# Attention and experts on one core: routing operands in PSUM, swapped banks, and a ones column written by ScalarE

## The chip, the cores and the metric

One core of a Trainium2 chip runs the whole program. The metric is the device time in microseconds of an execution. The kernel before took 220.68 us, the median of three runs (220.25 to 222.1).

## The reference

`x` is 32 sequences of 64 tokens with 128 channels, the context has the same shape. Two residual steps follow each other. The second one is where the routing stands that the change rewrites.

```
x = x + xattn(layernorm(x), ctx)          # 16 heads of 8 channels, rotary on q and k, softmax
x = x + ffn(layernorm(x))
# ffn: 16 experts of 64 hidden units, and one shared gated layer of 128 units
scores = softmax(xf @ gate_w.T);  orig = scores;  scores = scores + gate_b
group_scores = sum of the two largest of each group of 4 experts
keep the two groups with the largest group_scores, -inf elsewhere
idx = the two largest experts of what is kept;  weights = orig at idx
y = sum over the two of weight * (silu(x We1 + be1) * (x We3 + be3)) We2 + be2
z = silu(x ws1 + bs1) * (x ws3 + bs3) @ ws2 + bs2
result = y + z
```

## The kernel before

The 2048 tokens are 16 tiles of 128 rows (two sequences each), in 4 groups of 4 tiles. Every engine runs one list of operations, written out as a loop over steps `s`: the table `LAG` gives each kind of operation a lag, and operation `i` of a kind is issued in step `lag + i`. In a step the kinds come in the order in which the loop of that engine names them. Engines meet through semaphores alone, and an engine works through its list strictly in order.

**Projection stage.** `project(i)` multiplies the context and `x` of a tile into one of four PSUM banks (q, k and the values). VectorE's `rotate(i)` (L811 to L815) applies the rotary factors, `hi_values` (L824) and `lo_values` (L832) store the values as a float16 and its rounding error (`Vh`, `Vl`, each with rows of 9: 8 channels and a ninth column). GpSimd adds the rotated halves (L503) and computes rounding errors (L512, L514), ScalarE makes the high parts (L624), TensorE transposes them (L1064), ScalarE stores the stacks (L610). `rotate` of a group needs the group's standard deviations: VectorE's `norm_stats(g)` (L793, L796), for which the rows of `x` must have landed, then GpSimd's `deviations(g)` (L494, L496). In VectorE's order of a step `rotate` and `hi_values` come ahead of `norm_stats` of the next group, and `lo_values` behind it.

The ninth column of `Vh` is one where row and sequence belong together, so that the product with the probabilities also gives the sum of the softmax. Before, VectorE zeroes that column of `Vh` and `Vl` (L773, L774) ahead of everything else, then GpSimd writes the ones (L527), and `hi_values(0)` and `lo_values(0)` wait for these. VectorE then zeroes `ex` (L775) and three quarters of one slot of `QM` (L783), and the fourth quarter in step 2. ScalarE zeroes the other two slots.

**Attention stage.** Per tile: TensorE's scores (L1108), ScalarE's exponentials (L655) and their high part (L663), GpSimd's rounding error of the probabilities (L546, 128x1024), TensorE's products with the values into bank 4 (L1127 to L1129, the middle one with `Vl`), VectorE's reciprocal and division (L851, L861), then the projection, the second layer norm (L868 on VectorE, L551 to L556 on GpSimd, L682 on ScalarE), the transpose and its rounding error `x2l` (L882), and the logits of the router (bank 4, copied to `lgs` by L875).

**Routing.** `ROUTE` gives three rounds, over group 0, over group 1, and over groups 2 and 3 together (128x64 elements in the first two, 128x128 in the third). A round has six parts, `route(r, 0)` to `route(r, 5)`, put into the steps 35 to 38, 39 to 42 and 47 to 52, with ScalarE's exponential (L694) between the parts 0 and 1. Each VectorE operation of a round waits for the one ahead of it, except the sums of part 2. Part 0 is L910 and L911 (maximum of the logits, subtraction), part 1 L914 to L917 (softmax and bias), part 2 L922 to L925 (sums of pairs and their maximum), part 3 L932 to L941 (which groups stay), part 4 and 5 twice L948 to L952 (the largest), L956, L960 and L961 (the weights `cc`). All operands lie in SBUF: `gt0` to `gt6`, `gs`, `tt`, `lgs`.

**Expert stage.** 36 units: 4 chunks of 512 tokens, each with the shared layer first and then 8 pairs of experts. A unit is `up` (six products, banks 0 to 3), ScalarE's silu (L705), VectorE's `gated` (L973, and L980 with the weights `W` that came back from DRAM through a DMA), ScalarE's high part `Gh` (L714), GpSimd's rounding error `Gl` (L564, 128x512), and `down` (three products) into bank 6 for even chunks and 7 for odd ones. The chunk's weights come from `turn_c` (L1238) and `store_cT` (L721), and ScalarE's silu and exponential need different tables, loaded in between (1.28 us each). `up` lies at step 41 and later, so rounds 1 and 2 run between units. At the end of a chunk come a product with the bias (L1231), `store_y` (L731), `turn_out` (L1246) and `residual` (L990).

## Time and profile before

| what | value |
|---|---|
| median of three runs | 220.68 us (220.25 to 222.1) |
| the profiled execution | 219.78 us, its span 218.0 us |
| granted TensorE clock, mean | 0.922 |
| busy: TensorE, weight loads | 177.7 us (82%), 140.1 us (64%) |
| busy: VectorE, ScalarE, GpSimd | 163.9 us (75%), 140.9 us (65%), 137.1 us (63%) |
| chain that ended last | TensorE 33%, GpSimd 25%, VectorE 20%, issue 10%, DMA 4%, ScalarE 3% |

"Busy" is an average over stages with different limits, so it says little about one operation. The chain that ended last is followed back from the last instruction: at each point, it names what the next instruction had waited for, or the instruction ahead of it on its engine. "Issue" is time in which an engine waited for nothing that the profile shows. In lists of groups, a line number is followed by the engine, the operation, output<-inputs and their shapes. In lists in order of time, consecutive instructions of one line are joined, and the idle time ahead of an entry stands in brackets with what ended it. PE is TensorE, PEld its weight loads, DVE VectorE, ACT ScalarE, POOL GpSimd, SPq the queue that issues DMAs. The granted clock is a share of TensorE's full 2.4 GHz.

### The profile page before, as it was taken

Reading aid. Unit: us, or ns where it says so; the run is one execution under the profiler, and the core shown is the slowest. Engines: PE = TensorE matmul, PEld = TensorE weight load, DVE = VectorE, ACT = ScalarE, POOL = GpSimd, SP = SyncE. Lnnn points to the kernel's source line nnn. Section 1 sums busy time; section 2 is a strip of 40 time slices with the busy share of each in tenths; the row PEclk is TensorE's granted clock in tenths of the full one; section 3 lists DMA queues with packets and bytes.
Section 4 is the critical chain, followed back from the end, with each engine's and each line's share of the span. In section 5 each row is a group of like instructions: output and inputs, shape, how many; then the busy total and the mean of one; then the engine's idle time right before and its main releaser. Section 6 shows DMA issues by size and latency. Waiting matters only on the chain.

```text
span 218.0 us, 4639 instructions
## 1 busy us (share of the span) xinstructions
PE 177.7 (82%) x1538; PEld 140.1 (64%) x1538; DVE 163.9 (75%) x459; ACT 140.9 (65%) x265; POOL 137.1 (63%) x167
## 2 busy tenths in 40 slices
PE   2923998967897977776578799987989999999971
PEld 1923997946565755565567577855578768786840
DVE  1869899996797997559888895989986476655741
ACT  8425589976897999989235654864356465655531
POOL 4046979999499899999934245444256464556460
PEclk9995599996999999999655999997999999999997
DMA  5995046615024000000000423105121453055401
GB/s 153 256 357 219 2 134 87 99 20 84 1 41 67 4 1 5 2 3 0 5 0 6 141 68 131 50 20 182 49 83 64 137 176 127 8 165 176 139 2 48
DMA packets 29383, 18.04 MB, mean 83 GB/s; under 512 B 18912, under 2 KB 24048, under 8 KB 29360
## 3 DMA queue, kind: packets, MB, share of 16 engines
q1 hardware_dynamic: 29360, 17.75, 29.9%
q8 instruction: 12, 0.20, 0.4%
q14 instruction: 11, 0.09, 0.2%
HBM read 14.40 MB, written 1.18 MB: 71 GB/s over the span
## 4 chain that ended last, share of the span: by engine, by line
PE 33%; POOL 25%; DVE 20%; issue 10%; DMA 4%; ACT 3%; SPq 1%; POOLq 1%; DVEq 0%; ACTq 0%
PE ps L1185 9%; PE ps L1186 8%; PE ps L1187 8%; POOL shared L546 8%; POOL rs L503 5%; POOL ex L514 3%; POOL ex L512 3%; DVE G L980 2%; POOL rstd L553 2%; DVE ps L973 2%; DMA QM<-stacks 2%; POOL rstd L496 2%; DVE yt L861 2%; DMA W<-c_rows 1%; PE ps L1081 1%
## 5 line engine op out<-in xcount | busy, mean ns | idle before, releaser
L564 POOL TENSOR_TENSOR Gl<-G,Gh 128x512 fp32r<-128x512 f32 x36 | 46.5, 1293 | 46.0 <-ACT Gh L714 28.1
L705 ACT ACTIVATE sil<-ps,pb 128x512 f32<-128x512 f32 x36 | 24.7, 687 | 21.9 <-PE ps L1187 21.6
L546 POOL TENSOR_TENSOR shared<-shared 128x1024 f16<-128x1024 f32 x16 | 34.1, 2134 | 3.2 <-ACT shared L663 3.1
L973 DVE SCALAR_TENSOR_TENSOR ps<-ps,pb,sil 128x512 f32<-128x512 f32 x32 | 24.2, 756 | 15.6 <-POOL Gl L564 8.9
L714 ACT CAST Gh<-G 128x512 fp32r<-128x512 f32 x36 | 22.1, 615 | 14.5 <-DVE G L980 11.1
L980 DVE TENSOR_TENSOR G<-ps,W 128x512 f32<-128x512 f32 x32 | 22.1, 692 | 4.1 <-DMA W<-c_rows 2.9
L842 DVE TENSOR_REDUCE mx<-ps 128x8 f32<-128x512 f32 x32 | 20.9, 688 | 4.2 <-PE ps L1081 3.8
L610 ACT COPY stacks<-ps 128x1024 f16<-128x1024 f16 x16 | 16.2, 1011 | 6.2 <-PE ps L1064 6.2
L655 ACT ACTIVATE shared<-ps 128x512 f32<-128x512 f32 x32 | 17.7, 596 | 3.4 <-POOL shared L546 1.6
L624 ACT CAST ex<-rs 128x256 f16<-128x256 f32 x32 | 11.4, 406 | 9.5 <-POOL rs L503 9.5
L1185 PE MATMUL ps<-x2h,w3h 128*128 128x512 f32 x36 | 15.1, 420 | 3.0 <-DVE G L973 2.1
L663 ACT CAST shared<-shared 128x1024 f16<-128x1024 f32 x16 | 16.7, 1045 | 0.5
L1049 PE MATMUL ps<-pa,cT 128*128 128x256 f32 x32 | 12.6, 483 | 5.4 <-DVE Vl L832 3.9
L1064 PE MATMUL ps<-ident,ex 128*128 128x128 f16 x128 | 11.4, 241 | 6.4 <-POOL ex L514 6.4
L1185 PE MATMUL ps<-x2h,w1h 128*128 128x512 f32 x36 | 16.1, 448 | 0.0
L861 DVE TENSOR_TENSOR yt<-ps,rsum 64x64 f32<-64x64 f32 x64 | 14.2, 222 | 2.2 <-DVE rsum L851 0.2
L1185 PE MATMUL ps<-Gh,w2h 128*128 128x512 f32 x36 | 14.7, 409 | 1.4 <-POOL Gl L564 1.4
L503 POOL TENSOR_TENSOR rs<-rt 128x256 f32<-128x256 f32 x16 | 11.6, 727 | 6.0 <-DVE rt L815 5.4
L1081 PE MATMUL ps<-stacks,QM 128*128 128x64 f16 x256 | 13.0, 198 | 2.1 <-DMA QM<-stacks 1.4
L1186 PE MATMUL ps<-x2l,w1h 128*128 128x512 f32 x36 | 14.7, 407 | 0.0
L1187 PE MATMUL ps<-x2h,w1l 128*128 128x512 f32 x36 | 14.6, 405 | 0.0
L1186 PE MATMUL ps<-Gl,w2h 128*128 128x512 f32 x36 | 14.4, 399 | 0.0
(132 smaller groups left out, 521.1 us busy)
## 6 DMA issues: line engine op xcount, KB each, us to landing
W<-c_rows SPq DMA_DIRECT2D x64, 128.0 KB, 2.9
QM<-stacks SPq DMA_DIRECT2D x16, 128.0 KB, 3.8
shared<-in_w SPq DMA_DIRECT2D x3, 576.0 KB, 8.3
cT<-in_cT SPq DMA_DIRECT2D x3, 384.0 KB, 6.3
xs<-in_x SPq DMA_DIRECT2D x4, 256.0 KB, 7.4
out<-ob SPq DMA_DIRECT2D x4, 256.0 KB, 3.0
xT<-in_xT SPq DMA_DIRECT2D x3, 256.0 KB, 7.1
cT<-in_cT SPq DMA_DIRECT2D x2, 192.0 KB, 3.9
```

What stands on the lines that cost most here:

```text
L503: g_.tensor_tensor(rs[:, i % 3], rt[:, i % 2, 0], rt[:, i % 2, 1], ALU.add).then_inc(rs_ready, 1)
L546: g_.tensor_tensor(Pl[:, i % 2], P32[:, i % 2], Ph[:, i % RP], ALU.subtract).then_inc(pl_ready, 1)
L564: g_.tensor_tensor(Gl[:, u % 2], G32[:, u % 2], Gh[:, u % 3].bitcast(F32), ALU.subtract) \
L705: a_.activation(sil[:, u % 2], bank(pair_of(u)[0]), ACT.Silu, bias=pb[:, B_B1 + j:B_B1 + j + 1]) \
L714: a_.copy(Gh[:, u % 3], G32[:, u % 2]).then_inc(gh_ready, 1)
L842: v_.tensor_reduce(dst, bank(6 + b).rearrange("p (s r k) -> p s r k", s=NS, r=2), X, ALU.max) \
L861: v_.tensor_tensor(dst[:, :, h2], o[rows, :, b, h2, 0:D], rr.unsqueeze(2).broadcast_to([S, NP, D]), ALU.mult) \
L973: v_.scalar_tensor_tensor(out=G32[:, u % 2] if j == JE else h3, in0=h3, scalar=pb[:, B_B3 + j:B_B3 + j + 1], in1=sil[:, u % 2], op0=ALU.ad ...
L980: v_.tensor_tensor(G32[:, u % 2], h3, W[:, v % WR], ALU.mult).then_inc(G_ready, 1)
L1185: t_.matmul(o, wh[n][:, w], mh, start=start, stop=False)
L1186: t_.matmul(o, wh[n][:, w], ml, start=False, stop=False)
L1187: return t_.matmul(o, wl[n][:, w], mh, start=False, stop=stop)
```

## The change

- **Routing.** Each round uses one PSUM bank, 6 for the rounds 0 and 1 and 4 for round 2, as a scratch area of three 128-column tiles and some small ones. Of every routing operation with two tensors, one is now read from PSUM, with one exception: the subtraction of the maximum (part 0) still reads `lgs` and `tt0` from SBUF and only writes PSUM. For that, the score and the group maxima are computed twice, once into SBUF and once into PSUM, so a round has 30 operations in place of 28. ScalarE's exponential works in place in PSUM.
- **Banks.** `down` writes chunks 0 and 2 into bank 7 and chunks 1 and 3 into bank 6, and its first unit of chunk 0 waits until bank 7's former users are done.
- **The ones column.** Two ScalarE copies in step 5 write it, from two columns of 0 and 1 that come with the first constants. The two memsets of VectorE and two of GpSimd go. `Vl` loses its ninth column and is contiguous, and the product with it covers 32 of the 36 columns.
- **QM.** VectorE zeroes two quarters at the start, the third in step 3 and the fourth in step 4.
- **Steps.** The table of lags becomes a table of the steps themselves. Apart from the entries for QM on VectorE and the ones column, it gives each operation the step that it had.

```diff
-ROUTE_STEPS = 28
+ROUTE_STEPS = 30
+ROUTE_BANK = [6, 6, 4]
...
-A_WK, A_WV, A_WQ, A_M, A_COS, A_SIN, A_ID = 0, 128, 256, 384, 512, 640, 768
-A_Q, A_T, A_N = 256, 512, 896
+A_WK, A_WV, A_WQ, A_M, A_MK, A_COS, A_SIN, A_ID = 0, 128, 256, 384, 512, 514, 642, 770
+A_Q, A_T, A_N = 256, 514, 898
...
-LAG = {
...
+AT = {
...
+    "exp_logits": (36, 40, 48),
+    "route0": (35, 39, 47),
+    "route1": (36, 40, 48),
+    "route2": (37, 41, 50),
+    "route3": (37, 41, 50),
+    "route4": (38, 42, 52),
+    "route5": (38, 42, 52),
+    "zero_qm_act": (2, 3),
+    "zero_qm_dve": (3, 4),
+    "ones_column": (5,),
...
-        Vl_all = sb("Vl", [P, T * BT * H * VW], F16)
-        Vh, Vl = (v[:].rearrange("p (t b h w) -> p t b h w", b=BT, h=H, w=VW) for v in (Vh_all, Vl_all))
+        Vl = sb("Vl", [P, T, BT, H, D], F16)
+        Vh = Vh_all[:].rearrange("p (t b h w) -> p t b h w", b=BT, h=H, w=VW)
...
-            for b in range(BT):
-                if b == 0:
-                    pool.wait_ge(vh_zero, 1)
-                else:
-                    pool.wait_ge(vh_zero, 1 + b)
-                g_.memset(Vh[S * b:S * b + S, :, b, :, D], 1.0).then_inc(vh_zero, 1)
-            pool.wait_ge(vh_zero, 1 + BT)
...
+            def ones_column():
+
+                act.wait_ge(loaded_q, 16)
+                for b in range(BT):
+                    mine = pa[:, A_MK + b:A_MK + b + 1].unsqueeze(2).broadcast_to([P, T, H])
+                    a_.copy(Vh[:, :, b, :, D], mine).then_inc(vh_ones, 1)
...
-                a_.activation(gt[1][:, 0:n], gt[0][:, 0:n], ACT.Exp).then_inc(route_exp, 1)
+                lg = bank(ROUTE_BANK[r])[:, 0:n * E]
+                a_.activation(lg, lg, ACT.Exp).then_inc(route_exp, 1)
...
-                a_.activation(yo[:, n % 2], bank(6 + n % 2), ACT.Identity, bias=pb[:, B_S2:B_S2 + 1]) \
+                a_.activation(yo[:, n % 2], bank(7 - n % 2), ACT.Identity, bias=pb[:, B_S2:B_S2 + 1]) \
...
-            v_.memset(Vh[:, :, :, :, D], 0.0).then_inc(vh_zero, 1)
-            v_.memset(Vl[:, :, :, :, D], 0.0).then_inc(vl_zero, 1)
...
-            for z in range(ZP - 1):
+            for z in range(2):
...
-                v_.tensor_tensor(Vl[:, i, :, :, 0:D], src, Vh[:, i, :, :, 0:D], ALU.subtract).then_inc(vl_ready, 1)
+                v_.tensor_tensor(Vl[:, i], src, Vh[:, i, :, :, 0:D], ALU.subtract).then_inc(vl_ready, 1)
...
             def route(r, part):
 
                 g0, ng = ROUTE[r]
                 n = TG * ng
+                tiles = slice(TG * g0, TG * g0 + n)
                 full = [P, n, E]
+                sq = [P, n, NG, NG]
                 g_t = [a[:, 0:n] for a in gt]
                 t_t = [a[:, 0:n] for a in tt]
-                g_s = [a[:, 0:n * NG] for a in gs]
-                prob, score, kept = g_t[2], g_t[3], g_t[4]
+                best = gs[0][:, 0:n * NG].rearrange("p (t g) -> p t g", g=NG)
+                score, kept = g_t[3], g_t[4]
+
+                def of_psum(at, w):
+                    return bank(ROUTE_BANK[r])[:, at:at + n * w].rearrange("p (t e) -> p t e", e=w)
+
+                lg = lgs[:, tiles]
+                pa_, prob, pc_ = (of_psum(RT * E * m, E) for m in range(3))
+                q1, q2 = of_psum(RT * E * 3, NG), of_psum(RT * (E * 3 + NG), NG)
+                q4, q5 = (bank(ROUTE_BANK[r])[:, at:at + n] for at in (RT * (E * 3 + NG), RT * (E * 3 + NG + 1)))
                 if part == 0:
                     assert steps[0] == route_base[r]
-                    lg = lgs[:, TG * g0:TG * g0 + n]
                     dve.wait_ge(log_read, g0 + ng)
                     step(v_.tensor_reduce(t_t[0], lg, X, ALU.max))
-                    step(v_.tensor_tensor(g_t[0], lg, over(t_t[0], full, 2), ALU.subtract))
+                    step(v_.tensor_tensor(pa_, lg, over(t_t[0], full, 2), ALU.subtract))
                 if part == 1:
                     dve.wait_ge(route_exp, r + 1)
-                    step(v_.tensor_reduce(t_t[1], g_t[1], X, ALU.add))
+                    step(v_.tensor_reduce(t_t[1], pa_, X, ALU.add))
                     step(v_.reciprocal(t_t[2], t_t[1]))
-                    step(v_.tensor_tensor(prob, g_t[1], over(t_t[2], full, 2), ALU.mult))
-                    step(v_.tensor_tensor(score, prob, over(gb, full, 1), ALU.add))
+                    step(v_.tensor_tensor(prob, pa_, over(t_t[2], full, 2), ALU.mult))
+                    step(v_.tensor_tensor(score, prob, over(gb, full, 1), ALU.add), then_wait=False)
+                    step(v_.tensor_tensor(pa_, prob, over(gb, full, 1), ALU.add))
 
                 if part == 2:
                     s4 = score.rearrange("p t (g k) -> p (t g) k", k=GE)
+                    z4 = pa_.rearrange("p t (g k) -> p (t g) k", k=GE)
                     p6 = sums[:, 0:n * NG]
-                    step(v_.tensor_tensor(p6[:, :, 0:3], s4[:, :, 0:3], s4[:, :, 1:4], ALU.add), then_wait=False)
-                    step(v_.tensor_tensor(p6[:, :, 3:5], s4[:, :, 0:2], s4[:, :, 2:4], ALU.add), then_wait=False)
-                    step(v_.tensor_tensor(p6[:, :, 5:6], s4[:, :, 0:1], s4[:, :, 3:4], ALU.add))
-                    step(v_.tensor_reduce(g_s[4], p6, X, ALU.max))
+                    step(v_.tensor_tensor(p6[:, :, 0:3], z4[:, :, 0:3], s4[:, :, 1:4], ALU.add), then_wait=False)
+                    step(v_.tensor_tensor(p6[:, :, 3:5], z4[:, :, 0:2], s4[:, :, 2:4], ALU.add), then_wait=False)
+                    step(v_.tensor_tensor(p6[:, :, 5:6], z4[:, :, 0:1], s4[:, :, 3:4], ALU.add))
+                    step(v_.tensor_reduce(gs[0][:, 0:n * NG], p6, X, ALU.max), then_wait=False)
+                    step(v_.tensor_reduce(bank(ROUTE_BANK[r])[:, RT * E * 3:RT * E * 3 + n * NG], p6, X, ALU.max))
                 if part == 3:
 
-                    g4 = g_s[4].rearrange("p (t g) -> p t g", g=NG)
-                    sq = [P, n, NG, NG]
-                    other, own = over(g4, sq, 2), over(g4, sq, 3)
-                    sqv = [g_t[k].rearrange("p t (a b) -> p t a b", b=NG) for k in (4, 5)]
-                    step(v_.tensor_tensor(sqv[0], other, own, ALU.subtract))
-                    step(v_.scalar_tensor_tensor(out=g_t[5], in0=g_t[4], scalar=0.0, in1=over(below, full, 1),
+                    step(v_.tensor_tensor(pa_.rearrange("p t (a b) -> p t a b", b=NG), over(q1, sq, 2), over(best, sq, 3),
+                                          ALU.subtract))
+                    step(v_.scalar_tensor_tensor(out=g_t[5], in0=pa_, scalar=0.0, in1=over(below, full, 1),
                                                  op0=ALU.is_equal, op1=ALU.mult))
-                    step(v_.scalar_tensor_tensor(out=g_t[6], in0=g_t[4], scalar=0.0, in1=g_t[5],
+                    step(v_.scalar_tensor_tensor(out=g_t[6], in0=pa_, scalar=0.0, in1=g_t[5],
                                                  op0=ALU.is_gt, op1=ALU.add))
-                    step(v_.tensor_reduce(g_s[5].rearrange("p (t g) -> p t g", g=NG),
-                                          g_t[6].rearrange("p t (a b) -> p t a b", b=NG), X, ALU.add))
-
-                    step(v_.tensor_scalar(g_s[0], g_s[5], 1.5, -BIG, ALU.is_gt, ALU.mult))
+                    step(v_.tensor_reduce(q2, g_t[6].rearrange("p t (a b) -> p t a b", b=NG), X, ALU.add))
+
+                    step(v_.tensor_scalar(q1, q2, 1.5, -BIG, ALU.is_gt, ALU.mult))
                     step(v_.tensor_tensor(kept.rearrange("p t (g k) -> p t g k", k=GE),
                                           score.rearrange("p t (g k) -> p t g k", k=GE),
-                                          over(g_s[0].rearrange("p (t g) -> p t g", g=NG), [P, n, NG, GE], 3),
-                                          ALU.add))
-
-                def largest(src, sel, a, b, m1, m2):
-
-                    step(v_.tensor_reduce(m1, src, X, ALU.max))
-                    step(v_.tensor_tensor(a, src, over(m1, full, 2), ALU.is_equal))
-                    step(v_.tensor_tensor(b, a, over(rev, full, 1), ALU.mult))
-                    step(v_.tensor_reduce(m2, b, X, ALU.max))
-                    step(v_.tensor_tensor(sel, b, over(m2, full, 2), ALU.is_equal))
+                                          over(q1, [P, n, NG, GE], 3), ALU.add))
+
+                def largest(src, eq, sel):
+
+                    step(v_.tensor_reduce(q4, src, X, ALU.max))
+                    step(v_.tensor_tensor(eq, src, over(q4, full, 2), ALU.is_equal))
+                    step(v_.tensor_tensor(g_t[5], eq, over(rev, full, 1), ALU.mult))
+                    step(v_.tensor_reduce(q5, g_t[5], X, ALU.max))
+                    step(v_.tensor_tensor(sel, g_t[5], over(q5, full, 2), ALU.is_equal))
 
                 if part == 4:
-                    largest(kept, g_t[0], g_t[5], g_t[6], t_t[3], t_t[4])
-                    step(v_.scalar_tensor_tensor(out=g_t[1], in0=g_t[0], scalar=-BIGGER, in1=kept,
+                    largest(kept, pa_, pa_)
+                    step(v_.scalar_tensor_tensor(out=g_t[1], in0=pa_, scalar=-BIGGER, in1=kept,
                                                  op0=ALU.mult, op1=ALU.add))
                 if part == 5:
-                    largest(g_t[1], g_t[3], g_t[5], g_t[6], t_t[5], t_t[6])
-                    step(v_.tensor_tensor(g_t[5], g_t[0], g_t[3], ALU.add))
-                    v_.tensor_tensor(cc[:, TG * g0:TG * g0 + n], g_t[5], prob, ALU.mult).then_inc(cc_ready, ng)
+                    largest(g_t[1], pc_, g_t[2])
+                    step(v_.tensor_tensor(g_t[6], pa_, g_t[2], ALU.add))
+                    v_.tensor_tensor(cc[:, tiles], g_t[6], prob, ALU.mult).then_inc(cc_ready, ng)
...
+                    pe.wait_ge(vh_ones, BT)
...
-                    hi, lo = (v[:, i, :, 2 * n:2 * n + 2].rearrange("p b h w -> p b (h w)") for v in (Vh, Vl))
+                    hi = Vh[:, i, :, 2 * n:2 * n + 2].rearrange("p b h w -> p b (h w)")
+                    lo = Vl[:, i, :, 2 * n:2 * n + 2]
+                    part = o.rearrange("p (b h w) -> p b h w", b=BT, h=2)[:, :, :, 0:D]
                     t_.matmul(o, Ph[:, i % RP, c], hi, start=True, stop=False)
-                    t_.matmul(o, Ph[:, i % RP, c], lo, start=False, stop=False)
+                    t_.matmul(part, Ph[:, i % RP, c], lo, start=False, stop=False)
                     last = t_.matmul(o, Pl[:, i % 2, c], hi, start=False, stop=True)
...
-                    pe.wait_ge(mx_ready, BT * T)
+                    pe.wait_ge(mT_read, G)
+                    pe.wait_ge(x1_ready, T)
                 elif j == JE and n >= 2:
                     pe.wait_ge(yo_ready, n - 1)
                 if j == JE and n == 1:
-                    pe.wait_ge(mT_read, G)
-                    pe.wait_ge(x1_ready, T)
+                    pe.wait_ge(cc_ready, n + 1)
                 if j == 0:
                     pe.wait_ge(cT_ready, n + 1)
-                split(bank(6 + n % 2), 2, j, Gh[:, u % 3], Gl[:, u % 2],
+                split(bank(7 - n % 2), 2, j, Gh[:, u % 3], Gl[:, u % 2],
                       start=j == JE, stop=j == JE - 1) \
                     .then_inc(Y_part, 1)
...
+    own = np.kron(np.eye(BT, dtype=np.float32), np.ones((S, 1), np.float32))
```

## Rows read from the trace of the kernel before

**Rows 1.** The chain that ended last, 0 to 20: start, us, what.

```profile
3.10 1.79 issue
4.88 0.48 DVE Vl L774
...
14.53 0.78 DVE stat L793 x4
```

**Rows 2.** DMA issues at 2.59, then at 5.51: KB, us to landing.

```profile
xs<-in_x SPq DMA_DIRECT2D x1, 256.0 KB, 3.9
...
xs<-in_x SPq DMA_DIRECT2D x1, 256.0 KB, 7.4
```

**Rows 3.** By stretch: us, PE, PEld, DVE, ACT, POOL busy, clock, DMA, GB/s.

```profile
142.50:158.80 16.30, 13.52 (x45) 8.81 (x43) 15.41 (x33) 6.85 (x12) 6.44 (x5) 0.90 0.26 84
158.80:218.00 59.20, 53.33 (x232) 40.59 (x232) 33.87 (x48) 31.10 (x51) 30.95 (x24) 0.97 0.33 104
```

**Rows 4.** VectorE by line and form, 142.5 to 158.8: busy, mean ns, idle.

```profile
L950 DVE TENSOR_TENSOR gt<-gt,pb 128x128 f32<-128x128 f32 x2 | 1.6, 818 | 0.1
L952 DVE TENSOR_TENSOR gt<-gt,tt 128x128 f32<-128x128 f32 x2 | 1.3, 630 | 0.1
L932 DVE TENSOR_TENSOR gt<-gs 128x128 f32<-128x128 f32 x1 | 1.2, 1182 | 0.0
L949 DVE TENSOR_TENSOR gt<-gt,tt 128x128 f32<-128x128 f32 x2 | 0.8, 422 | 0.1
...
L925 DVE TENSOR_REDUCE gs<-sums 128x32 f32<-128x192 f32 x1 | 0.4, 352 | 0.0
...
L960 DVE TENSOR_TENSOR gt<-gt 128x128 f32<-128x128 f32 x1 | 0.3, 292 | 0.0
```

**Rows 5.** GpSimd in order of time: start, us, line, operation, count.

```profile
98.51 2.13 POOL L546 TENSOR_TENSOR shared<-shared 128x1024 f16<-128x1024 f32 x1
...
149.18 2.67 POOL L564 TENSOR_TENSOR Gl<-G,Gh 128x512 fp32r<-128x512 f32 x2 [3.18 <-ACT Gh L714]
155.22 1.29 POOL L564 TENSOR_TENSOR Gl<-G,Gh 128x512 fp32r<-128x512 f32 x1 [3.37 <-ACT Gh L714]
```

**Rows 6.** VectorE in order of time, 98 to 105.

```profile
98.38 0.98 DVE L861 TENSOR_TENSOR yt<-ps,rsum 64x64 f32<-64x64 f32 x4
...
99.65 1.06 DVE L911 TENSOR_TENSOR gt<-lgs,tt 128x64 f32<-128x64 f32 x1
...
103.27 0.85 DVE L916 TENSOR_TENSOR gt<-gt,tt 128x64 f32<-128x64 f32 x1
104.16 0.23 DVE L917 TENSOR_TENSOR gt<-gt,pb 128x64 f32<-128x64 f32 x1
```

**Rows 7.** The chain that ended last, at 126.

```profile
126.17 1.30 POOL Gl L564
```

**Rows 8.** VectorE by line and form, whole span.

```profile
L973 DVE SCALAR_TENSOR_TENSOR ps<-ps,pb,sil 128x512 f32<-128x512 f32 x32 | 24.2, 756 | 15.6 <-POOL Gl L564 8.9 <-ACT sil L705 6.6
...
L882 DVE TENSOR_TENSOR x2l<-ps,x2h 128x128 fp32r<-128x128 f32 x16 | 4.5, 283 | 0.8 <-ACT x2h L675 0.6
...
L851 DVE RECIPROCAL rsum<-ps 128x16 f32<-128x16 f32 x16 | 4.1, 253 | 3.5 <-PE ps L1129 3.4
...
L973 DVE SCALAR_TENSOR_TENSOR G<-ps,pb,sil 128x512 f32<-128x512 f32 x4 | 3.0, 752 | 2.2 <-ACT sil L705 2.2
...
L915 DVE RECIPROCAL tt<-tt 128x8 f32<-128x8 f32 x1 | 0.2, 203 | 0.0
```

**Rows 9.** VectorE in order of time, 17 to 28.

```profile
17.77 0.91 DVE L783 MEMSET QM<- 128x1024 f32 x1 [0.16 <-issue]
18.59 0.23 DVE L811 TENSOR_TENSOR rt<-ps,pa 128x128 f32<-128x128 f32 x1
...
27.41 0.29 DVE L811 TENSOR_TENSOR rt<-ps,pa 128x128 f32<-128x128 f32 x1 [1.06 <-PE ps L1054]
```

**Rows 10.** ScalarE in order of time, at 25.

```profile
25.33 1.01 ACT L610 COPY stacks<-ps 128x1024 f16<-128x1024 f16 x1 [1.47 <-PE ps L1064]
```

More of the change, by code:

```diff
@@ L288, in program, with at @@
         last_unit = [UNITS.index((n, JE - 1)) for n in range(NC)]
-        STEPS = max(LAG[n] for n in ("turn_out", "residual", "store_y", "down", "lo_g", "hi_g")) + UN
-        def met(s, what, count):
-            i = s - LAG[what]
-            return [i] if 0 <= i < count else []
-        def tile_at(s, what):
-            return met(s, what, T)
-        def unit_at(s, what):
-            return met(s, what, UN)
-        def group_at(s, what):
-            return [i // TG for i in met(s, what, T) if i % TG == TG - 1]
-        def next_group_at(s, what):
-            return [i // TG + 1 for i in met(s, what, T) if i % TG == 0 and i // TG + 1 < G]
-        def chunk_at(s, what):
-            return [last_unit.index(i) for i in met(s, what, UN) if i in last_unit]
-        def round_at(s, what):
-            late = [0, 0, LAG["late_" + what]]
-            return [r for r, (g, n) in enumerate(ROUTE) if s - LAG[what] - late[r] == TG * (g + n) - 1]
-        def experts_at(s, what):
-            return [before_experts.index(i) for i in met(s, what, UN) if i in before_experts]
+        STEPS = 1 + max(max(when) for when in AT.values())
+        def at(s, what):
+            return [i for i, when in enumerate(AT[what]) if when == s]
         def unit(u):
             return UNITS[u]
-        early_units = max(0, LAG["scores1"] + T - LAG["up"])
+        early_units = sum(when <= AT["scores1"][T - 1] for when in AT["up"])
         def pair_of(u):
@@ L1009, in _ @@
+                for r in at(s, "route3"):
                     route(r, 3)
-                for u in unit_at(s, "gated"):
+                for u in at(s, "gated"):
                     gated(u)
-                for r in round_at(s, "route1"):
+                for r in at(s, "route1"):
                     route(r, 1)
-                for i in tile_at(s, "lo_values"):
+                for i in at(s, "lo_values"):
                     lo_values(i)
-                for n in chunk_at(s, "residual"):
+                for n in at(s, "residual"):
@@ L1120, in values @@
                     pe.wait_ge(yt_ready, 4 * i)
-                if tiles_before("logits", i + LAG["values"], False) >= TG:
-                    pe.wait_ge(log_read, tiles_before("logits", i + LAG["values"], False) // TG)
+                if tiles_before("logits", AT["values"][i], False) >= TG:
+                    pe.wait_ge(log_read, tiles_before("logits", AT["values"][i], False) // TG)
                 for n in range(NP):
@@ L1171, in logits @@
                 pe.wait_ge(wl_ready, 4)
-                pe.wait_ge(yt_ready, 4 * tiles_before("values", i + LAG["logits"], True))
+                pe.wait_ge(yt_ready, 4 * tiles_before("values", AT["logits"][i], True))
                 if i % TG == 0 and i >= TG:
```

208 lines of the change are left out of this document (120 added, 88 removed), and 6 rows, old and new, of the table AT.

## The prediction

> **What bounds the kernel now.** I read the chain of waits first, then stage by stage the busy time of the engines, then the order of instructions on VectorE and GpSimd where the chain lies on VectorE. The span falls into stretches with different limits, and the change touches three of them.
>
> At the start (to about 27 us) the chain lies on VectorE: two memsets of the values' ninth column (Vh, Vl), the zeroes of `ex`, three quarters of QM, then the statistics of group 0 [rows 1]. The row of the second memset says 0.48 us, but 1.79 us of "issue" stand ahead of it, with no wait in the code [rows 1]. Either these 512 single halfwords take about 2.3 us a memset and the row hides most of it, or VectorE starts late whatever it does first. I leave that open, since another limit makes it indifferent: loads. x of group 0 lands 3.9 us after its issue at 2.59, at 6.5; x of group 1 lands 7.4 us after 5.51, at 12.9 [rows 2].
>
> In the middle (56 to 98 us) GpSimd's rounding errors of the probabilities set the period; the change adds nothing there. From 98 to 117 us VectorE has no gap: last attention tiles and routing round 0.
>
> From 142.5 to 158.8 us VectorE is busy 15.41 us (by joined rows) of 16.30, and TensorE 13.52 at a granted clock of 0.90. Behind 158.8 the chain is TensorE's, busy 53.33 of 59.20 us [rows 3]. What is gained ahead of that stretch should move it forward as a whole.
>
> **Why the routing steps are slow.** In round 2 the means of four lines stand far above their like: L949 422 ns, L950 818, L952 630 (two each), L932 1182; an unstalled one of 128x128 is L960 with 292 [rows 4]. GpSimd runs one long operation over each: two from 149.18 to 151.85, one from 155.22 to 156.51, and L950 and L952 end just behind them [rows 4, 5]. In round 0 L911 takes 1.06 us and L916 0.85 under the probabilities' subtraction [rows 5, 6]. All these read two tensors from SBUF. But the four `yt` operations at 98.38, one operand in PSUM, take 0.98 us together, most of it inside the GpSimd operation that began at 98.51 [rows 5, 6]. So an operation with two SBUF inputs waits until GpSimd's running one ends, one with a single SBUF input does not.
>
> **The change, part by part.**
>
> *Round 2 (parts 2 to 5).* Every stalled line there gets one operand in PSUM. Excess: 2 x (0.422-0.292) + 2 x (0.818-0.292) + 2 x (0.630-0.292) + (1.182-0.292) = 0.26 + 1.05 + 0.68 + 0.89 = 2.88 us [rows 4]. The second `tensor_reduce` of part 2 is new: it does not follow a wait, so it costs between nothing and its own 0.35 us [rows 4]; I take 0.26. Net 2.6 us, all on VectorE's chain. Part 1's stall and its new copy of the score lie ahead of ScalarE's table load and silu and cost nothing; without that cover they would cost 0.3. Next to be late is TensorE: 16.3 - 2.6 leaves 13.7 us against its 13.52 busy, part of that at the low clock (0.90). This just fits, and less idling cannot lower the clock, so I keep 2.6 and put 1 us less at the bad end.
>
> *Round 0.* L916 loses 0.85 - 0.23 (L917, not stalled) = 0.6 us [rows 6] and L932 under 0.1. L911 keeps both inputs (logits and maximum) in SBUF; only its output moves. It still stalls, 1.06 us. Two new steps cost up to 0.23 + 0.25, as they follow each other without waits I take 0.3. Net gain 0.35, between 0.1 and 0.6.
>
> *Round 1.* Its only long stall is on the last operation (L961), under the Gl that GpSimd computes from 126.17 to 127.47; the gated unit behind it waits for that Gl anyway, and the chain lies on it [rows 7]. Gain 0. Its two new steps (0.3) fit into VectorE's gaps at 117 and 120 us.
>
> *PSUM operands.* Price of a PSUM operand in a small operation: L882 reads one and takes 283 ns, L960 none and 292; a scalar_tensor_tensor of 512 elements that writes PSUM takes 756 ns, one that writes SBUF 752 [rows 8]. So 0 +- 5 ns. The other bound: reciprocal of 16 elements from PSUM 253 ns, of 8 from SBUF 203 [rows 8]; if none of these 50 ns came from the eight more elements, 50 per read and as much per write, 0.1 us a step. I take 0, since L882 is the nearest kind.
> The Trainium skill ("VectorE: DVE Perf Modes", section "The TRN2 errata") says the opposite of this row: 58 fixed cycles from SBUF, 120 from PSUM, that is 65 ns more per instruction at its 0.96 GHz. By it the 51 steps of rounds 0 and 2 on the chain that touch PSUM would cost 3.3 us, and the time would be 219.8. The row of L882 speaks against it.
>
> *Start.* VectorE drops two memsets and one quarter of QM (1.07 us with its gap). By the first reading the statistics of group 0 would be due at 4.9 and wait for x at 6.5, by the second they start near 8.5. But after tile 0's rotation and hi values come the statistics of group 1, and these need x landed at 12.9, where before they began at 14.53 [rows 1, 2]: 1.5 us gained, not more. Then tile 1 as before; the last quarter of QM stood ahead of tile 2 (17.77) and now stands behind it, so tile 2 starts 2.4 us earlier (16.2, was 18.59) [rows 9]. Both remaining quarters then come behind tiles 2 and 3, 1.07 each: tile 4 only 0.3 earlier. There slack helps: tile 6 waited 1.06 us for TensorE until 27.41 [rows 9], and TensorE's projections wait for transposed stacks, which follow tile 2's early end. So tile 6 starts about 1.3 us earlier, and from there VectorE, GpSimd and ScalarE pace each other. I take 1.3, between 0.3 and 1.5.
>
> *Ones on ScalarE.* Two copies of 256 halfwords at step 5, 0.4 to 1.2 us each (at worst as slow per element as the first reading makes the memset). ScalarE is idle 1.47 us ahead of the next store of stacks at 25.33 [rows 10]; the rest is absorbed there. Cost 0; without the cover 0.8 to 1.0. GpSimd's two memsets go from a stretch where it waits anyway.
>
> *Values.* Eight of 24 products per tile shrink from 36 to 32 columns with a gap in the output. They start 25 ns apart and GpSimd sets the period: 0.
> The Trainium skill ("PSUM — Partial Sum Buffer", section "Specifications (TRN2)") warns that a non-contiguous pattern slows matmuls significantly; no row here shows that form. Were these eight twice as slow, three tiles on the chain would lose 0.6 us.
>
> *Banks and tables.* Banks 6 and 7 swap for the experts' output: the new waits (all x1 stored, both cc rounds done) are over long before each use. The table of due steps gives every operation the step it had.
>
> **Sum.** 2.6 + 0.35 + 1.3 = 4.25 us. The profiled execution took 219.78 us with a span of 218.0; the span becomes 213.8 and that execution 215.5. It lies 0.90 below the median of the runs, 220.68, so I forecast **216.4 us**.
>
> **Rivals.**
> (a) The start gives nothing: the later quarters of QM hold up tiles 3 and 4 and TensorE does not pick it up. For it: only 0.3 us is left at tile 4. 220.68 - 2.95 = 217.7. Chance 0.10.
> (b) More: with shorter gaps TensorE keeps its full clock in the stretch of round 2. At 0.90 [rows 3] a tenth of its 13.52 us, 1.3 us, is lost to the 1.2 GHz level there; with 0.2 us more at the start that is 1.5 on top: 214.9. Chance 0.10.
> (c) A PSUM operand costs something between, 50 to 65 ns on 51 steps, 2.6 to 3.3 us: 219.0 to 219.8, around 219.5. Chance 0.08.
> (d) It does not do what it says: GpSimd also holds back an operation with one SBUF input. Then only the start (1.3) is left, minus new steps (0.6): 220.0. The four `yt` operations speak against it. Chance 0.05.
> (e) Slower: a step's write to PSUM must be read by the next, and each of the 28 PSUM steps per round pays 0.1 us (the far bound). From 4.25 / 51 = 83 ns a step it eats the gain; at 0.1 on 79 steps, less 0.7 us of gaps, it costs 7.2: 220.68 - 4.25 + 7.2 = 223.6. Chance 0.07.
> The forecast itself has 0.60.
>
> **Numbers.** Its own range: start 0.3 to 1.5, round 0 0.1 to 0.6, round 2 1.6 to 2.8, so 215.8 to 218.7. With (b) down to 214.6, and the near side of (c) up to 219.0. About 1% of 220.68, 2.2 us, is what a measurement can tell from no change. Faster by more: the forecast, (a), (b): 0.80. Within: (c), (d): 0.13. Slower: (e): 0.07.
>
> **What would show it.** L932, L949, L950 and L952 at 0.29 us in round 2 with GpSimd's subtraction over them; L916's successor at 0.23 in round 0 and L911's still near 1 us; statistics of group 1 starting at 13.0; tile 2's rotation at 16.2; the last stretch as long as before (59 us). Unstalled small steps at 0.28 us or more for 64 elements would mean that PSUM has a price, and steps of 1 us that GpSimd still holds them. A wait of TensorE or ScalarE for the transposed stacks at 22 to 26 us would sink the start's gain.

## The result, and the profile after

The changed kernel took 214.14 us (median of 4 runs, 212.77 to 215.57), the kernel before beside it 220.47 (220.05 to 222.1). The ratio is 0.9746, 95% interval 0.9700 to 0.9791: faster by 5.6 us. A second set of runs gave 0.9787 (0.9738 to 0.9836), 4.7 us. The forecast was 4.25 us less, 216.4 us. The ratio on the 220.68 us shown gives 215.1. That lies inside the whole range (214.6 to 219.0), but only because rival (b) had widened it: the forecast's own terms reached down to 215.8. The median of 214.14 lies half a microsecond below the whole range. The profiled execution took 213.85 us with a span of 212.0, against 219.78 and 218.0.

From the page of the changed kernel: busy time (share of the span) and instructions by engine, and the chain that ended last by engine.

```profile
PE 177.4 (84%) x1538; PEld 140.2 (66%) x1538; DVE 157.9 (74%) x463; ACT 143.3 (68%) x267; POOL 134.0 (63%) x165
...
PE 41%; DVE 10%; POOL 7%; issue 3%; ACT 3%; DMA 2%; POOLq 1%; SPq 0%; DVEq 0%; ACTq 0%
```

The shares of the second line add up to 67%: this chain is followed back to 63.7 us only, where the one before reached the start, so the two rows of shares can't be held against each other. From the same place on (63.7 us here, 65.9 before), VectorE has 21.8 us of the chain where it had 33.4, and TensorE 87.9 where it had 63.9.

By stretch (us, then PE, PEld, DVE, ACT, POOL busy, granted clock, DMA share, GB/s), the two stretches that answer to [rows 3]:

```profile
138.90:152.90 14.00, 11.88 (x45) 7.68 (x44) 12.69 (x34) 6.82 (x12) 6.48 (x5) 1.00 0.32 98
152.90:212.00 59.10, 53.34 (x233) 40.58 (x232) 33.87 (x48) 31.09 (x51) 30.93 (x24) 0.99 0.34 104
```

The last stretch is as long as it was (59.10 against 59.20), as forecast. The stretch of round 2 is 14.0 us instead of 16.3, and VectorE does in 12.7 us, new steps included, what took 15.4. Its steps by line and form in that stretch (busy us, mean ns, idle), to hold against [rows 4]:

```profile
L972 DVE TENSOR_TENSOR ps<-gt,ps 128x128 f32<-128x128 f32 x2 | 0.6, 295 | 0.1
L974 DVE TENSOR_REDUCE ps<-gt 128x8 f32<-128x128 f32 x2 | 0.6, 295 | 0.1
L973 DVE TENSOR_TENSOR gt<-ps,pb 128x128 f32<-128x128 f32 x2 | 0.6, 291 | 0.1
...
L953 DVE TENSOR_REDUCE ps<-sums 128x32 f32<-128x192 f32 x1 | 0.4, 351 | 0.0
L956 DVE TENSOR_TENSOR ps<-ps,gs 128x128 f32<-128x128 f32 x1 | 0.3, 300 | 0.0
L975 DVE TENSOR_TENSOR ps<-gt,ps 128x128 f32<-128x128 f32 x1 | 0.3, 295 | 0.0
```

L972, L973, L975 and L956 are the old L949, L950, L952 and L932. All take 0.29 to 0.30 us, where [rows 4] had 0.42, 0.82, 0.63 and 1.18. GpSimd's subtraction still lies over such steps. It and two of the steps under it, in order of time:

```profile
146.63 1.30 POOL L575 TENSOR_TENSOR Gl<-G,Gh 128x512 fp32r<-128x512 f32 x1 [0.51 <-ACT Gh L733]
147.11 0.29 DVE L975 TENSOR_TENSOR ps<-gt,ps 128x128 f32<-128x128 f32 x1
...
149.98 1.29 POOL L575 TENSOR_TENSOR Gl<-G,Gh 128x512 fp32r<-128x512 f32 x1 [2.06 <-ACT Gh L733]
150.79 0.29 DVE L983 TENSOR_TENSOR gt<-ps,gt 128x128 f32<-128x128 f32 x1
```

So the stalls are gone, and an operand in PSUM has next to no price: 286 to 300 ns, where the same form with all operands in SBUF took 292. The largest difference in the stretch is 17 ns, for a small step that reads and writes PSUM (L964, 199 ns; the old L940, 182).

To compare traces of several kernels I use the **lead**: how much earlier than in the trace of the kernel before the same instruction starts. For the changed kernel it is 2.36 us at tile 6's rotation, 2.19 at the first output tile (61.72 before), 2.26 at tile 13's sums (101.50), 3.08 at tile 15's (109.67), 3.04 at the second gated unit (122.96), 4.13 at the third (127.46), 3.59 at the seventh (136.16), 3.61 at 142.48, 5.91 at 157.30, and 5.92 at the end. So the gain arises in four places: the start, round 0 (0.82), the end of round 1 (1.1, of which 0.5 stays) and round 2 (2.3).

### The profile page after: what moved, and what is told of

Same layout as the page of the kernel before. It is cut to its first block, busy times and chain, and to the rows that moved or that the text cites. A ratio compares the mean times of both kernels' runs of the same rounds, so it can differ in the third digit from the quotient of the medians.

```text
span 212.0 us, 4642 instructions
## 1 busy us (share of the span) xinstructions
PE 177.4 (84%) x1538; PEld 140.2 (66%) x1538; DVE 157.9 (74%) x463; ACT 143.3 (68%) x267; POOL 134.0 (63%) x165
## 3 DMA queue, kind: packets, MB, share of 16 engines
HBM read 14.40 MB, written 1.18 MB: 73 GB/s over the span
## 4 chain that ended last, share of the span: by engine, by line
PE 41%; DVE 10%; POOL 7%; issue 3%; ACT 3%; DMA 2%; POOLq 1%; SPq 0%; DVEq 0%; ACTq 0%
PE ps L1211 10%; PE ps L1212 9%; PE ps L1213 9%; POOL shared L557 5%; DVE yt L876 3%; PE ps L1257 2%; PE ps L1131 2%; DMA W<-c_rows 1%; POOL rstd L564 1%; PE ps L1153 1%; DVE G L1003 1%; PE ps L1204 1%; PE ps L1272 1%; DMA c_rows<-c 1%; PE ps L1264 1%
## 5 line engine op out<-in xcount | busy, mean ns | idle before, releaser
L1213 PE MATMUL ps<-x2h,w3l 128*128 128x512 f32 x36 | 14.3, 398 | 0.0
L1212 PE MATMUL ps<-x2l,w3h 128*128 128x512 f32 x36 | 14.3, 397 | 0.0
```

The source lines that it names most:

```text
L1212: t_.matmul(o, wh[n][:, w], ml, start=False, stop=False)
L1213: return t_.matmul(o, wl[n][:, w], mh, start=False, stop=stop)
```

## The experiments

Every one computes the whole reference. Times of one group were taken on one chip; the kernel before had 220.03 us (218.41 to 220.75) beside the first four and 220.13 (218.82 to 222.38) beside the second four. The ninth, with its own mark, is given where it stands.

### The two halves apart

The new start with the old routing:

```diff
 # changed kernel, route() as in the kernel before
-ROUTE_STEPS = 30
-ROUTE_BANK = [6, 6, 4]
+ROUTE_STEPS = 28
```

> The changed kernel with the routing as before (28 steps, every operand in SBUF); the new start, the ones on ScalarE, the values' 32-column products and the swapped banks stay. Theory A (start and routing are both worth something and add up): VectorE's lead over the kernel before at tile 6's rotation is 2.4 us, about 2.2 reaches the end: 218.2 us, ratio 0.990; the stalls of 0.42 to 1.18 us on the routing lines of round 2 are back. Rival B (the start's lead is absorbed by GpSimd's period in the middle, all the gain is the routing's): 220.5, ratio 1.00. Rival C (the start is worth what the sum said, 1.3 us): 219.2, ratio 0.994.

Measured: 217.45 us, ratio 0.9912 (0.9870 to 0.9954). The old start with the new routing:

```diff
 # changed kernel, start of the kernel before
+            v_.memset(Vh[:, :, :, :, D], 0.0).then_inc(vh_zero, 1)
+            v_.memset(Vl[:, :, :, :, D], 0.0).then_inc(vl_zero, 1)
...
-            for z in range(2):
+            for z in range(3):
                 zero_qm(z)
```

> The changed kernel with the start of the kernel before (both memsets of the ninth column on VectorE, the ones on GpSimd, three quarters of QM ahead of the statistics, products of 36 columns); routing in PSUM and the swapped banks stay. Theory A: what the two traces gained behind the start, 6.0 - 2.3 = 3.7 us: 216.8, ratio 0.983; steps of round 2 at 0.29 us with GpSimd's subtraction over them. The sum of the prediction: round 0 0.35 + round 2 2.6 = 2.95: 217.5, ratio 0.987. Rival B (all the gain is the routing's): 214.6, ratio 0.973.

Measured: 216.82 us, ratio 0.9894 (0.9831 to 0.9957). Both halves gain; the rival that the start is absorbed falls (its 1.00 is outside the interval). The product of the ratios, 0.981, lies inside the interval of the second set for the whole change and just above that of the first. The intervals are too wide to tell 1.3 from 2.2 us at the start. The leads tell more. With the new start and the old routing the lead is 2.73 at tile 13 and still 2.73 at tile 15, 2.84 at the third gated unit and at 142.48, 3.23 at 157.30. With the old start and the new routing it goes from -0.71 to 0.12 at tile 15, 1.18 at the third gated unit, 0.66 at 142.48 and 2.89 at 157.30. So rounds 0, 1 and 2 owe 0.82, 0.5 and most of 2.3 us to the routing alone, and none of it to the start.

The stretch of round 2 with the new start and the old routing, and four of its lines there (the old L952, L932, L949 and L950):

```profile
139.60:155.50 15.90, 11.99 (x46) 7.73 (x44) 14.87 (x33) 6.92 (x12) 6.63 (x5) 1.00 0.28 86
```

```profile
L966 DVE TENSOR_TENSOR gt<-gt,tt 128x128 f32<-128x128 f32 x2 | 1.9, 958 | 0.1
L946 DVE TENSOR_TENSOR gt<-gs 128x128 f32<-128x128 f32 x1 | 1.2, 1177 | 0.0
L963 DVE TENSOR_TENSOR gt<-gt,tt 128x128 f32<-128x128 f32 x2 | 0.8, 380 | 0.1
...
L964 DVE TENSOR_TENSOR gt<-gt,pb 128x128 f32<-128x128 f32 x2 | 0.6, 294 | 0.1
```

The stalls are back, but the granted clock is 1.00 (2.4 GHz throughout), where the kernel before had 0.90, part of the time at 1.2 GHz [rows 3]. The stretch takes 15.9 us, 0.4 less than before. That is no gain from the clock: the old L950 happened to meet no GpSimd operation here, so the stalls add up to 2.4 us where [rows 4] gave 2.9, and VectorE is busy 14.87 us where it was 15.41. These 0.5 us leave nothing of the 0.4 for the clock. At equal clock, the removal of these 2.4 us of stalls is worth 15.9 - 14.0 = 1.9 us.

### What held VectorE at the end of round 1

In the kernel before, only round 1's probabilities go to PSUM, so that the last step (`cc`) has one operand there:

```diff
+                if r == 1:
+                    prob = bank(7)[:, 0:n * E].rearrange("p (t e) -> p t e", e=E)
```

> The kernel before, where only the probabilities of round 1 lie in PSUM (bank 7, free until the second expert's output), so that the last step of round 1, the product into cc, has one operand there. The prediction's view (the gated unit behind that step waits for GpSimd's rounding error of the unit before, which ends at 127.47): the step takes 0.23 us instead of 1.20, but the unit still starts about 1.1 us after it, and nothing is gained. Theory A (it waits for the error of two units before, long done, and VectorE was held by its own step): the unit starts right behind the step, about 1 us sooner than before (lead of 1.0 us at the third gated unit), of which 0.4 to 0.6 us are left where TensorE and ScalarE take over: 220.0 against 220.5.

The kernel before there (L961 is the product into `cc`, L973 the third gated unit; the subtraction of [rows 7] runs until 127.47):

```profile
126.34 1.20 DVE L961 TENSOR_TENSOR cc<-gt 128x64 f32<-128x64 f32 x1
127.46 0.75 DVE L973 SCALAR_TENSOR_TENSOR ps<-ps,pb,sil 128x512 f32<-128x512 f32 x1
```

VectorE and GpSimd in this kernel (L963 is the product into `cc`, L975 the third gated unit):

```profile
127.05 0.22 DVE L963 TENSOR_TENSOR cc<-gt,ps 128x64 f32<-128x64 f32 x1
127.19 0.75 DVE L975 SCALAR_TENSOR_TENSOR ps<-ps,pb,sil 128x512 f32<-128x512 f32 x1
...
126.80 1.38 POOL L564 TENSOR_TENSOR Gl<-G,Gh 128x512 fp32r<-128x512 f32 x1 [0.90 <-ACT Gh L714]
```

The gated unit starts at 127.19, while GpSimd's error of the unit before it runs until 128.18. So it does not wait for that, and the prediction's step falls. In the code it waits for the error of two units before (`gl_ready, u - 1`). The lead goes from -0.72 to 0.27 at this unit, 0.99 us, and at 136.16, still 0.52 us above -0.72, where ScalarE and TensorE pace the work. The time of its one run, 221.24 us, shows no gain: from 157 to 167 the clock was 0.83 (1.00 in the kernel before), and 1.6 us were lost there, in a part that the edit does not touch. The changed kernel shows the same in its own trace:

```profile
123.02 1.29 POOL L575 TENSOR_TENSOR Gl<-G,Gh 128x512 fp32r<-128x512 f32 x1 [0.90 <-ACT Gh L733]
...
123.20 0.22 DVE L984 TENSOR_TENSOR cc<-gt,ps 128x64 f32<-128x64 f32 x1
123.33 0.75 DVE L996 SCALAR_TENSOR_TENSOR ps<-ps,pb,sil 128x512 f32<-128x512 f32 x1
```

### What a memset of single halfwords costs

```diff
             v_.memset(Vl[:, :, :, :, D], 0.0).then_inc(vl_zero, 1)
+            dve.wait_ge(vl_zero, 1)
+            v_.memset(Vl[:, :, :, :, D], 0.0).then_inc(vl_zero, 1)
```

> The kernel before with the memset of the ninth column of Vl (512 single halfwords a partition, 72 bytes apart) done twice, one after the other. Theory A (it takes VectorE 2.27 us though its row says 0.48): the statistics of group 0 start 2.3 us later, at 12.7, and the end moves by about 2.2 us: 222.7. Rival (the row's 0.48 us is the whole of it, and the 1.79 us of issue ahead of the second memset was a late start of the engine): they start 0.5 to 0.6 us later, at 11.0, and the time is 220.5 to 221.1.

```profile
4.88 0.48 DVE L774 MEMSET Vl<- 128x512 f16 x1 [1.79 <-issue]
7.29 0.48 DVE L776 MEMSET Vl<- 128x512 f16 x1 [1.93 <-issue]
...
12.81 0.81 DVE L795 BATCH_NORM_STATS2 stat<-xs 128x6 f32<-128x128 f32 x4
```

The statistics of group 0 start at 12.81 instead of 10.41: a memset of 512 halfwords (18 bytes apart; the 72 of the expectation is a slip) takes VectorE 2.3 to 2.4 us, 4.4 to 4.7 ns each, while its row shows 0.48. The rest stands as "issue" ahead of the next row. Of the 2.4 us, 1.25 were left at tile 6 and 1.6 at the end (221.34 us in its one run): as in the change, tiles 5 and 6 absorb part. The Trainium skill ("VectorE: DVE Perf Modes", section "Zero memsets can be issued as uint32 (trn2)") says that a memset takes one cycle per element whatever the type; at 0.96 GHz, the clock that the same page of the Trainium skill gives, 512 elements would be an estimated 0.53 us. That is near the row and a quarter of what the engine needed here; the measurement decides.

### How long an operation is held

In the kernel before, GpSimd's error of a gated unit as two operations (the engines that wait for it count both, which the cut leaves out):

```diff
-                g_.tensor_tensor(Gl[:, u % 2], ...).then_inc(gl_ready, 1)
+                for q in (slice(0, CH // 2), slice(CH // 2, CH)):
+                    g_.tensor_tensor(Gl[:, u % 2, q], ...).then_inc(gl_ready, 1)
```

> The kernel before, with GpSimd's rounding error of a gated unit as two operations of 256 columns, about 0.65 to 0.75 us each, instead of one of 512 in 1.3 us. Theory A (an operation of VectorE with two SBUF inputs is held only until GpSimd's running operation ends): in round 2 no routing step is held over 0.7 us, so that none takes more than 1.0; the last step of round 1, 1.20 before, takes at most 0.9; two more short steps can be held, since there are twice as many ends. Rival (VectorE and GpSimd share the bandwidth for as long as GpSimd works, or a held operation waits for GpSimd's queue to run dry): the longest steps stay at 1.1 to 1.2 us.

```profile
125.11 1.48 POOL L565 TENSOR_TENSOR Gl<-G,Gh 128x256 fp32r<-128x256 f32 x2 [0.68 <-ACT Gh L715]
...
125.33 0.65 DVE L961 TENSOR_TENSOR gt<-gt 128x64 f32<-128x64 f32 x1
126.01 0.67 DVE L962 TENSOR_TENSOR cc<-gt 128x64 f32<-128x64 f32 x1
...
150.45 0.84 DVE L953 TENSOR_TENSOR gt<-gt,tt 128x128 f32<-128x128 f32 x1
```

In place of one step of 1.20 us under one GpSimd operation there are two of 0.65 and 0.67 under two half ones, and the longest of round 2 takes 0.84 instead of 1.34 (the longer of the two L950). The first ends with the first half and the second with the second. So a step with two SBUF inputs is held until the running operation of GpSimd ends, and the next one may slip in before or be held again; it is not slowed in proportion. The sum of the stalls is little smaller: in parts 3 to 5 of round 2 I count 2.5 us over 0.29 a step, against 2.88 [rows 4]. Time 219.03 us against 218.77, one run each: nothing gained by shorter pieces. The Trainium skill ("SBUF — State Buffer", section "SBUF: two separate sides") describes it as an exclusive lock for the whole instruction and no split of the bandwidth, between a GpSimd operation that reads SBUF and an operation of VectorE with two SBUF inputs; these rows agree.

### The stall that the change left

The changed kernel with the maximum of the logits in PSUM, so that the first subtraction of a round has one SBUF input:

```diff
-                    step(v_.tensor_reduce(t_t[0], lg, X, ALU.max))
-                    step(v_.tensor_tensor(pa_, lg, over(t_t[0], full, 2), ALU.subtract))
+                    step(v_.tensor_reduce(q4, lg, X, ALU.max))
+                    step(v_.tensor_tensor(pa_, lg, over(q4, full, 2), ALU.subtract))
```

> The changed kernel, but the maximum of the logits also lies in PSUM, so that the first subtraction of a round reads one tensor from SBUF and one from PSUM. Theory A (only an operation with two SBUF inputs is held by GpSimd): it takes 0.22 to 0.24 us in round 0 under GpSimd's subtraction, where it took 0.73, and 0.29 in round 2 where it took 0.46; 0.5 us more lead behind round 0, 0.5 at the end. Rival (a strided or broadcast PSUM read is as slow, or any operation is held): 0.7 to 1.1 us again.

The changed kernel, then this one:

```profile
96.01 2.13 POOL L557 TENSOR_TENSOR shared<-shared 128x1024 f16<-128x1024 f32 x1
...
97.50 0.73 DVE L936 TENSOR_TENSOR ps<-lgs,tt 128x64 f32<-128x64 f32 x1
```

```profile
97.01 2.13 POOL L557 TENSOR_TENSOR shared<-shared 128x1024 f16<-128x1024 f32 x1
...
98.16 0.23 DVE L936 TENSOR_TENSOR ps<-lgs,ps 128x64 f32<-128x64 f32 x1
...
135.04 0.29 DVE L936 TENSOR_TENSOR ps<-lgs,ps 128x128 f32<-128x128 f32 x1
```

The mechanism is confirmed: under the same 2.13 us operation the step takes 0.23. The gain is not. The stall falls between tile 12's sums and tile 13's. With it in place (0.73 to 1.08 us in four traces) the lead changes there by -0.02 to 0.11 us, without it by 0.00. The period of 3.41 us there is GpSimd's (its operations start at 97.01 and 100.43); VectorE's stall lies beside it and costs nothing. From tile 13 to tile 15 the lead grows by 0.82 us, as in the other four (0.82 to 0.84), and in round 2 by 1.87. The time was 214.85 us in one run.

### The room that was left at the start

In the changed kernel VectorE waits 1.3 and 1.8 us for x, and both late quarters of QM come behind those waits. One edit puts them into the waits:

```diff
-    "zero_qm_dve": (3, 4),
+    "zero_qm_dve": (1,),
...
-            for z in range(2):
+            for z in range(3):
```

> The changed kernel, with QM's third quarter ahead of the statistics of group 0 and the fourth between the first values and the statistics of group 1, where VectorE waits 1.3 and 1.8 us for x. Theory A: the fills of 1.07 us vanish in those waits; tile 3's rotation starts 1 us sooner and tile 4's 2 us sooner (18.8 instead of 20.8). Of that 0.5 to 1 us reach the end if VectorE bounds tiles 2 to 7 there: 213.8. Rival (TensorE's projections or the loads of x bound these tiles, as their wait for TensorE at tile 6 before the change says): tile 6 at most 0.3 us sooner, no gain, 214.5.

```profile
5.08 0.91 DVE L802 MEMSET QM<- 128x1024 f32 x1 [0.16 <-issue]
6.21 0.88 DVE L812 BATCH_NORM_STATS2 stat<-xs 128x6 f32<-128x128 f32 x4 [0.23 <-DMA xs<-in_x]
...
10.54 0.91 DVE L802 MEMSET QM<- 128x1024 f32 x1 [0.16 <-issue]
12.64 0.87 DVE L812 BATCH_NORM_STATS2 stat<-xs 128x6 f32<-128x128 f32 x4 [1.19 <-DMA xs<-in_x]
```

Measured: 213.31 us, ratio 0.9712 (0.9662 to 0.9761), 1.6 below the changed kernel beside it (214.91), though the intervals overlap. The lead is 2.82 at tile 4's rotation (1.15 in the changed kernel) and 3.97 at tile 6's: VectorE did bound these tiles. When x lands differs from trace to trace, so the cleaner measure is from the statistics of group 1 to tile 6's rotation: 10.80 us here, 12.84 in all four traces of kernels with QM's late quarters. That is 2.0 us. The profiled execution then lost nearly three of its 3.97 between 39 and 62 us (last section).

With the maximum in PSUM and ScalarE's two copies of ones moved ahead of the first tile as well:

```diff
+            ones_column()          # ScalarE, behind the cast of ident
...
-                for n in at(s, "ones_column"):
-                    ones_column()
```

> The changed kernel with three edits: the maximum in PSUM, QM's quarters in the two waits for x, and ScalarE's ones in its idle time ahead of the first tile instead of ahead of tile 2's store of stacks. Theory A: 0.5 us at round 0, 0 to 1 us at the start, 0 to 0.3 from the store of stacks that no longer waits at 22.5: 0.5 to 1.5 us in all, ratio 0.970 against the kernel before. Rival (what the start gains is taken back by GpSimd's period in the middle and TensorE's clock): ratio 0.974, not told from the changed kernel.

ScalarE in order of time:

```profile
7.93 0.30 ACT L618 CAST ident<-pa 128x128 f16<-128x128 f32 x1
8.14 2.46 ACT L602 CAST Vh<-pa 128x256 f16<-128x256 f32 x2
10.89 0.71 ACT L643 CAST ex<-rs 128x256 f16<-128x256 f32 x2 [0.29 <-POOL rs L521]
```

Measured: 212.88 us, ratio 0.9671 (0.9622 to 0.9721). The changed kernel beside it, five rounds too:

> The changed kernel once more, in five rounds, as the mark for the two kernels beside it. Theory A (the start is worth 2.2 to 2.5 us and the routing 3.7, each beside a spread of about 1 us between executions that comes from TensorE's granted clock between 48 and 60 us): ratio 0.973 to 0.979, 214.5 us. Rival (the parts' ratios, 0.9912 and 0.9894, are right and multiply): 0.981.

214.91 us, 0.9787 (0.9738 to 0.9836). The intervals are apart: this version beats the changed kernel by 2.0 us. The ones (1.23 us for 256 halfwords, 4.8 ns each) fit into an idle time of 2.8 us. From the statistics of group 1 to tile 6's rotation this version takes 10.80 us too, as with QM's edit alone: at tile 6 the ones' new place gave nothing. At the end the parts were not separated; the maximum in PSUM, by the section above, has no part in the 2.0.

## Why the prediction was right, and where it was wrong

**The mechanism** (one SBUF operand is not held, two are; PSUM costs next to nothing): right. L932, L949, L950 and L952 came down to 0.29 us, as forecast; small steps of 64 elements took 0.22 to 0.23. With that rivals (c), (d) and (e) fall. For (c) and (e) the trace gives no 50 to 100 ns a step; against (d) speaks a step of 0.23 us under GpSimd's 2.13. The 120 cycles against 58 that the prediction cites from the Trainium skill ("VectorE: DVE Perf Modes", section "The TRN2 errata") are not to be seen: 295 ns with a PSUM input, 292 without.

**Round 2**, forecast 2.6: 2.3 in the first trace, 1.85 to 2.3 in the six traces with the new routing, so 0.3 to 0.75 over-sized. The steps gave what the sum said: VectorE's busy time in the stretch fell by 2.7 us (15.41 to 12.69). But its idle time grew by 0.4 (0.89 to 1.31), which the sum had put at nothing. Part of that is a wait for the broadcast weights:

```profile
145.21 0.69 DVE L1003 TENSOR_TENSOR G<-ps,W 128x512 f32<-128x512 f32 x1 [0.45 <-DMA W<-c_rows]
```

The clock in this stretch went from 0.90 to 1.00, as rival (b) had it, but its 1.3 us did not come: TensorE was busy 11.88 of 14.00 us and did not bound the stretch, and the old routing at clock 1.00 leaves nothing for it (above). That trace also had the clock at 1.00 with the stalls in place, so the shorter gaps are not shown to be what raised it. The total came out near (b)'s 214.9 for other reasons.

**Round 1**, forecast 0: this step was wrong. [rows 7] shows GpSimd's operation on the chain and the unit behind it, and the prediction took the end of the one as the release of the other. What waited for that end was VectorE's own `cc` step, held with its two SBUF inputs; the unit stood in the queue behind it. 1.0 to 1.1 us at the unit, 0.5 us of it for good. The wait in the code (`u - 1`) would have told it.

**Round 0**, forecast 0.35: 0.82, the term was under-sized. The named parts were right: L941 (old L916) 0.85 to 0.23, L956 (old L932) 0.30 to 0.23, and the two new steps, that start 0.14 and 0.17 us behind their twins, cost 0.31 as taken. Left out were small gaps that also went: 0.12 us twice behind the statistics of a tile, and 0.17 of idle time ahead of tile 14's `yt`. What makes the gap behind the statistics 0.10 or 0.22 us I cannot tell. L911's stall (now L936) stayed, as forecast, and was free.

**The start**, forecast 1.3: the first pair of traces says 2.36 at tile 6, but that is one draw. In four traces with the new start and QM's late quarters the lead there is 1.41, 1.73, 2.36 and 2.57, mean 2.02. In the four with the old start (memsets single) it is 0, 0.32, 1.07 and 1.15, mean 0.64: the kernel before was profiled in its slowest start, with 1.06 us of wait at tile 6 [rows 9]. The difference of the means is 1.4, close to the 1.3, but one of the steps to it was wrong. The statistics of group 1 were forecast at 13.0 and started at 12.0 to 13.2 in these four, as x landed (14.45 with the old start). Tile 2's rotation was forecast at 16.2 and came at 15.29 in the first trace, tile 4's was forecast 0.3 us earlier and came 1.15 earlier:

```profile
12.21 0.87 DVE L812 BATCH_NORM_STATS2 stat<-xs 128x6 f32<-128x128 f32 x4 [1.80 <-DMA xs<-in_x]
...
15.29 0.28 DVE L830 TENSOR_TENSOR rt<-ps,pa 128x128 f32<-128x128 f32 x1
...
17.24 0.91 DVE L802 MEMSET QM<- 128x1024 f32 x1 [0.16 <-POOL rs L521]
```

From the statistics of group 1 to tile 6's rotation VectorE takes 12.84 us with the new start and 11.81 with the old one where nothing holds it up, as one quarter of QM more stands in that path. With x landing as it did, this part is worth 0.3 to 1.4 us, mean 0.9. The other 0.5 is the old start's wait for TensorE at tile 6. The prediction counted this wait as slack and put it down to the transposed stacks. But TensorE computed tile 6's projection without a gap, most of the time at 1.2 GHz. The row of the kernel before, then that of the old start with the new routing, where VectorE did not wait:

```profile
25.09 1.17 PE L1049 MATMUL ps<-pa,cT 128*128 128x256 f32 x2
```

```profile
24.91 0.65 PE L1076 MATMUL ps<-pa,cT 128*128 128x256 f32 x2
```

The granted clock from 24.9 to 27.4 was 0.56 in the first and 1.00 in the second. So the wait belonged to the low clock of that execution, and that the 1.3 was met so closely is in part luck.

Rival (a) falls with the ratio of the start alone. That the lead reaches the end undiminished was right. The ones on ScalarE were costed at nothing; they pushed the store of stacks behind them to 22.49, joined to them without a gap, so the cover was just used up, and their earlier place in the best version gave nothing at tile 6.

**The values**, forecast 0: right. The products of 32 columns with a gap in the output start 25 ns apart, as those of 36 did, and take 180 ns in the mean (178 before), so the slowdown that the prediction quotes from the Trainium skill ("PSUM — Partial Sum Buffer", section "Specifications (TRN2)") does not show here.

**The sum** by these sizes: 1.4 + 0.8 + 0.5 + 2.1 = 4.8 us, between the two measured ratios (5.6 and 4.7). The forecast's 4.25 lacked the 0.5 of round 1 and the 0.5 of round 0, and had 0.5 too much in round 2. That these misses partly cancel is luck.

## What to carry to other kernels

Where VectorE works beside GpSimd, look for operations with two SBUF inputs whose duration ends with GpSimd's: moving one operand to PSUM removes the stall, but it pays only where VectorE sets the pace. When the chain names another engine's operation, check in the code which semaphore the next instruction waits for before you give it that wait; it may merely stand behind an operation that was held. And compare the start of a kernel over several traces: the landing of one DMA and TensorE's granted clock each moved it here by about a microsecond.
